# DLRM lookup, interaction and tower: one-hots of one table each, the sample products in smaller pieces, weights fetched by another queue

## What was changed

Four edits are made together. A one-hot instruction now makes the 256 columns of one table, where it made 512 columns of two. The products of a tile are made in four pieces of 8 groups (32 samples) where there were two of 16; each piece follows one block of the first tower layer or one half of a lookup. The one-hots of the next chunk are made behind the half lookups, ahead of the transposes of the second tile, and the transposes of the gathered rows of the second tile come behind all blocks of the first layer. In the fill, ScalarE's DMA queue fetches the tower's weights in place of SyncE's, with fetches placed in the list of steps; the ids of the first two tables come in a DMA of their own, and the first loads of SyncE's queue stand in another order. The last round has the same changes of order.

```diff
-GRAM_Q = 16
+GRAM_Q = 8
...
-        look_up = lambda p, chunk=0: of(chunk, "lookup", [p])
+        look_up = lambda p, h, chunk=0: (of(chunk, "lookup", [p], [h]) + onehots(
+            chunk * NEXT + DS * p + DS // 2 * h + RING, chunk * NEXT + DS * p + DS // 2 * (h + 1) + RING))
         looked_up = lambda p, chunk=0: of(chunk, "looked up", [p])
-        both = lambda p: look_up(p) + looked_up(p) + onehots(DS * p + RING, DS * (p + 1) + RING)
+        both = lambda p: look_up(p, 0) + look_up(p, 1) + looked_up(p)
...
-                 + both(3) + pairs[2:] + both(4)
-                 + layer1s[:2] + grams_of(0, 0) + layer1s[2:3] + grams_of(0, 1)
-                 + between(layer1s[3:] + rows_of(1, 0) + rows_of(1, 1) + rows_of(1, 2), samples_of(0, 0)))
-        AHEAD = look_up(0, 1) + onehots(NEXT + RING, NEXT + DS + RING)
-        FURTHER = look_up(1, 1)
-        ROUND = (START + AHEAD + grams_of(1, 0) + FURTHER + grams_of(1, 1) + looked_up(0, 1) + looked_up(1, 1)
-                 + between(onehots(NEXT + DS + RING, NEXT + 2 * DS + RING) + AFTER, samples_of(0, 1)))
+                 + both(3) + pairs[2:] + both(4))
+        for r in range(GR):
+            START += layer1s[r:r + 1] + grams_of(0, r)
+        ROWS = between(rows_of(1, 0) + rows_of(1, 1) + rows_of(1, 2), samples_of(0, 0))
+        AHEAD = []
+        for r in range(GR):
+            AHEAD += look_up(r // 2, r % 2, 1) + grams_of(1, r)
+        AHEAD += looked_up(0, 1) + looked_up(1, 1)
+        ROUND = START + ROWS + AHEAD + between(AFTER, samples_of(0, 1))
...
-        FIRST = (FILL + grams_of(0, 0) + of(0, "weights", range(2)) + rows_of(1, 0) + grams_of(0, 1)
-                 + of(0, "weights", range(2, 4)) + rows_of(1, 1)
-                 + between(of(0, "weights", range(4, 6)) + rows_of(1, 2), samples_of(0, 0))
-                 + AHEAD + grams_of(1, 0) + FURTHER + grams_of(1, 1) + looked_up(0, 1) + looked_up(1, 1)
-                 + between(onehots(NEXT + DS + RING, NEXT + 2 * DS + RING), samples_of(0, 1)))
+        FIRST = (FILL + grams_of(0, 0) + weights(0) + grams_of(0, 1) + weights(1) + fetch(2, 3) + grams_of(0, 2)
+                 + rows_of(1, 0) + grams_of(0, 3) + weights(2) + weights(3) + fetch(4, 5)
+                 + between(rows_of(1, 1) + weights(4) + weights(5) + rows_of(1, 2), samples_of(0, 0))
+                 + AHEAD + samples_of(0, 1))
...
-        LAST = (START + AFTER + grams_of(1, 0) + grams_of(1, 1)
-                + of(0, "layer1 step", [N_P], range(M1))
+        LAST = START + between(ROWS, AFTER)
+        for r in range(GR):
+            LAST += grams_of(1, r) + of(0, "layer1 step", [N_P], [r])
...
             load_idx(0, 0)
-            for n in range(3):
-                load_table(n)
-            load_idx(1, 0)
-            load_dense(0)
-            for n in range(3, NL):
+            load_table(0)
+            load_idx(1, 0)
+            load_table(1)
+            load_dense(0)
+            for n in range(2, NL):
                 load_table(n)
-
-            sp.wait_ge(raw_split, (NL - RAWS) // RAWS * RAWS + RAWS)
-            load_weights(0)
-            load_weights(1)
...
-            for n in range(2, len(WEIGHTS)):
-                sp.wait_ge(raw_w_split, n - 1)
-                load_weights(n)
...
-                for k in range(KD):
-                    made = nc.vector.tensor_scalar(onehot[:, step % RING, k, :, :], ids_bc[:, 2 * p:2 * p + 2, :],
+                for k, t in product(range(KD), range(2)):
+                    made = nc.vector.tensor_scalar(onehot[:, step % RING, k, t, :], ids_bc[:, 2 * p + t, :],
                                                    row_no[:, d * KD + k:d * KD + k + 1], None, ALU.is_equal)
...
+            def fetch_weights(i, n):
+                raw_part, _, _, src = WEIGHTS[n]
+                if n < 2:
+
+                    act.wait_ge(raw_split, (NL - RAWS) // RAWS * RAWS + RAWS)
+                else:
+                    act.wait_ge(raw_w_split, n - 1)
+                act.dma_start(raw_part, src).then_inc(raw_w_loaded[n % 2], 16)
```

More of the change, by code:

```diff
@@ L137, in dlrm_tower @@
         ids_bc_loaded = [sem(f"ids_bc_loaded{h}") for h in range(2)]
+        ids_bc_first = sem("ids_bc_first")
         onehot_made = sem("onehot_made")
@@ L197, in dlrm_tower @@
+        for r in range(GR):
[6 more added lines that the diff above has]
+        ROUND = START + ROWS + AHEAD + between(AFTER, samples_of(0, 1))
         split = lambda first, last: of(0, "split", range(first, last))
+        fetch = lambda *n: of(0, "fetch", n)
@@ L198, in dlrm_tower @@
         FILL = (onehots(0, 2) + split(0, 2) + onehots(2, RING) + split(2, 4)
                 + of(0, "dense vector") + of(0, "dense parts") + both(0) + split(4, 6) + both(1) + rows_of(0, 0)
-                + split(6, 8) + both(2) + rows_of(0, 1) + split(8, 10) + both(3) + both(4))
-        FIRST = (FILL + grams_of(0, 0) + of(0, "weights", range(2)) + rows_of(1, 0) + grams_of(0, 1)
-                 + of(0, "weights", range(2, 4)) + rows_of(1, 1)
-                 + between(of(0, "weights", range(4, 6)) + rows_of(1, 2), samples_of(0, 0))
-                 + AHEAD + grams_of(1, 0) + FURTHER + grams_of(1, 1) + looked_up(0, 1) + looked_up(1, 1)
-                 + between(onehots(NEXT + DS + RING, NEXT + 2 * DS + RING), samples_of(0, 1)))
+                + split(6, 8) + both(2) + rows_of(0, 1) + split(8, 10) + fetch(0, 1) + both(3) + both(4))
@@ L207, in dlrm_tower @@
+        weights = lambda n: of(0, "weights", [n])
+        FIRST = (FILL + grams_of(0, 0) + weights(0) + grams_of(0, 1) + weights(1) + fetch(2, 3) + grams_of(0, 2)
+                 + rows_of(1, 0) + grams_of(0, 3) + weights(2) + weights(3) + fetch(4, 5)
+                 + between(rows_of(1, 1) + weights(4) + weights(5) + rows_of(1, 2), samples_of(0, 0))
+                 + AHEAD + samples_of(0, 1))
         own = lambda steps: [(chunk + 1, *step) for chunk, *step in steps]
         late = samples_of(0, 1)
-        LAST = (START + AFTER + grams_of(1, 0) + grams_of(1, 1)
-                + of(0, "layer1 step", [N_P], range(M1))
-                + late[:ENDS[0]] + own(pairs[:1]) + late[ENDS[0]:ENDS[1]] + own(pairs[1:2])
+        LAST = START + between(ROWS, AFTER)
@@ L212, in dlrm_tower @@
+        for r in range(GR):
+            LAST += grams_of(1, r) + of(0, "layer1 step", [N_P], [r])
+        LAST += (
+                late[:ENDS[0]] + own(pairs[:1]) + late[ENDS[0]:ENDS[1]] + own(pairs[1:2])
                 + late[ENDS[1]:]
@@ L217, in dlrm_tower @@
         TR_USE = {tuple(at): n for n, at in enumerate(
-            [at for chunk, *at in FIRST if chunk == 0 and at[0] in ("lookup", "rows")])}
+            [at for chunk, *at in FIRST if chunk == 0 and at[0] in ("looked up", "rows")])}
         assert [at for ahead in (1, 0) for chunk, *at in ROUND
-                if chunk == ahead and at[0] in ("lookup", "rows")] == [list(at) for at in TR_USE]
+                if chunk == ahead and at[0] in ("looked up", "rows")] == [list(at) for at in TR_USE]
         assert len(TR_USE) == TRS and TRS % 2 == 0
@@ L245, in dlrm_tower, with ids_of @@
         HALVES = [(0, 6), (6, NL)]
-        def ids_of(h, chunk):
-            a, b = HALVES[h]
+        def ids_of(a, b, chunk):
             return lookup_ids[a:b, bass.ds(chunk * NCOL, NCOL)].unsqueeze(0).to_broadcast([P, b - a, NCOL])
@@ L256, in load_ids_bc @@
                 a, b = HALVES[h]
-                sp.dma_start(ids_bc[:, a:b, :], ids_of(h, chunk)).then_inc(ids_bc_loaded[h], 16)
+                sp.dma_start(ids_bc[:, a:b, :], ids_of(a, b, chunk)).then_inc(ids_bc_loaded[h], 16)
             def load_next_ids_bc(h, i):
@@ L282, in load_next_dense @@
                 load_dense(i + 1)
-            def load_weights(n):
-                raw_part, _, _, src = WEIGHTS[n]
-                sp.dma_start(raw_part, src).then_inc(raw_w_loaded[n % 2], 16)
             def load_table(n):
@@ L353, in _, with look_up @@
             pe.wait_ge(ident_ready, 1)
[L355 to L358, removed]
+            def look_up(i, p, h, first=False):
+                n = TR_USE["looked up", p]
+                if h == 0:
+                    pe.wait_ge(tr_evac, TRS * i + n + 1)
+                if h == 0 and first:
                     pe.wait_ge(raw_split, 2 * p + 2)
-                for d in range(DS):
+                for d in range(DS // 2 * h, DS // 2 * (h + 1)):
                     step = p * DS + d
@@ L380, in gram_products @@
                 if r == 0:
-                    vectors_at = TR_USE["lookup", LP - 1] if s == 0 else TR_USE["rows", 1, len(UNITS[1]) - 1]
+                    vectors_at = TR_USE["looked up", LP - 1] if s == 0 else TR_USE["rows", 1, len(UNITS[1]) - 1]
                     pe.wait_ge(tr_evac, TRS * i + vectors_at + 3)
@@ L510, in make_onehots @@
                 if p == 0 and d == 0:
-                    dve.wait_ge(ids_bc_loaded[0], 16 * (i + 1))
```

(17 more changed lines are left out.)

## The program it belongs to

```
ids: (2048, 26) int32; tbl_f: (1000 to 125000, 128) f32
e = stack([tbl_f[ids[:, f]] for f in range(26)], axis=1)
combined = concatenate([e, r_dense_x[:, None, :]], axis=1)      # (2048, 27, 128)
z = einsum('bfd,bgd->bfg', combined, combined)[:, triu_i, triu_j]  # 351 pairs
h = concatenate([z, r_dense_x], axis=1)
h = maximum(h @ W_top1 + b_top1, 0)     # 479 -> 512
h = maximum(h @ W_top2 + b_top2, 0)     # 512 -> 256
y = h @ W_top3                          # 256 -> 1
```

## The kernel as it stood

| | |
|---|---|
| median of 3 runs | 628.56 us (627.34 to 630.72) |
| the profiled execution's own time, and its span | 626.87 us, 625.1 us |
| busy: TensorE matmul, weight load | 394.2 us (63%), 357.4 us (57%) |
| busy: VectorE, ScalarE, GpSimd | 229.9 us (37%), 143.8 us (23%), 270.7 us (43%) |
| mean granted TensorE clock | 0.779 |
| one-hot, L525 (128x512) | 320, 487 ns each |
| gather issue on GpSimd, L340 | 256, 1054 ns each |
| copy of the products, L599 (128x416) | 32, 907 ns each |
| chain that ended last | TensorE 56%, issue 31% |

### One profiled run, no edit

One profiled execution on the slowest core, in us unless ns is written; L12 is line 12 of the kernel. 1 busy time (PEld: TensorE's weight loads), 2 busy tenths in 40 slices (PEclk: granted clock), 3 DMA queues, 4 the chain that ended last, 5 costly groups with the idle time before them and its releaser, 6 DMA issues.

```text
span 625.1 us, 15176 instructions
## 1 busy us (share of the span) xinstructions
PE 394.2 (63%) x6320; PEld 357.4 (57%) x6320; DVE 229.9 (37%) x837; ACT 143.8 (23%) x225; POOL 270.7 (43%) x263
## 2 busy tenths in 40 slices
PE   0872173875549664594827948299463976549967
PEld 0861062864439563593717927198352975449856
DVE  2990033550406422082402714046140650406242
ACT  1630040411104130150302313032120321104332
POOL 6887636083541716227170463605445073630000
PEclk9995566995759877697867969589595996859987
DMA  6732121031111201013010310103111040110000
GB/s 176 275 109 68 50 87 46 23 63 30 35 35 25 79 17 46 22 47 68 12 51 9 67 52 17 50 0 86 34 28 39 13 81 25 38 29 9 2 3 2
DMA packets 25384, 30.41 MB, mean 49 GB/s; under 512 B 7728, under 2 KB 19504, under 8 KB 25360
## 3 DMA queue, kind: packets, MB, share of 16 engines
q0 software_dynamic: 8192, 16.79, 9.9%
q1 hardware_dynamic: 15312, 12.61, 7.7%
q10 hardware_dynamic: 1856, 0.66, 0.7%
HBM read 30.03 MB, written 0.01 MB: 48 GB/s over the span
## 4 chain that ended last, share of the span: by engine, by line
PE 56%; issue 31%; another core or an unknown queue 5%; ACT 3%; POOL 3%; DMA 2%; DVE 0%; ACTq 0%; POOLq 0%
PE tr_ps L365 22%; PE gram_ps L390 15%; PE tr_ps L376 4%; PE tower_ps L412 4%; PE tower_ps L413 3%; PE tower_ps L414 3%; POOL rows L340 3%; ACT vecs L599 2%; PE tower_ps L408 2%; PE tower_ps L468 1%; DMA rows<-in_tbl,idx 1%; ACT work L602 1%; DMA raw_w<-in_w_rows 1%; PE tr_ps L412 0%
## 5 line engine op out<-in xcount | busy, mean ns | idle before, releaser
L340 POOL DMA_INDIRECT rows<-in_tbl,idx x256 | 269.9, 1054 | 282.8 <-PE tr_ps L376 205.4
L390 PE MATMUL gram_ps<-vecs 128*26 128x26 f32 x4096 | 97.4, 203 | 187.7 <-issue 177.9
L525 DVE TENSOR_SCALAR onehot<-ids_bc,row_no 128x512 fp32r<-128x512 int16 x320 | 136.4, 487 | 167.9 <-PE tr_ps L365 144.5
L390 PEld LDWEIGHTS gram_ps<-vecs 128*26 128x26 f32 x4096 | 70.5, 115 | 215.8 <-issue 211.5
L365 PE MATMUL tr_ps<-onehot,table_hi 128*128 128x256 f32 x640 | 169.5, 302 | 21.4 <-issue 17.6
L365 PE MATMUL tr_ps<-onehot,table_lo 128*128 128x256 f32 x640 | 164.5, 294 | 0.0
L365 PEld LDWEIGHTS tr_ps<-onehot,table_hi 128*128 128x128 f32 x640 | 131.2, 205 | 23.6 <-issue 18.7
L365 PEld LDWEIGHTS tr_ps<-onehot,table_lo 128*128 128x128 f32 x640 | 131.0, 205 | 0.0
L599 ACT ACTIVATE work<-gram_ps 128x416 f32<-128x416 f32 x32 | 29.0, 907 | 289.9 <-PE gram_ps L390 289.9
L599 ACT ACTIVATE vecs<-tr_ps 128x512 f32<-128x512 f32 (+1 forms) x80 | 68.4, 879 | 96.1 <-PE tr_ps L365 48.6
L540 DVE STREAM_TRANSPOSE work<-work 128x32 f32<-128x32 f32 x416 | 54.8, 194 | 38.0 <-issue 33.3
(11 more groups left out here) (55 smaller groups left out, 275.7 us busy)
## 6 DMA issues: line engine op xcount, KB each, us to landing
work<-in_lookup_tbl SPq DMA_DIRECT2D x8, 512.0 KB
rows<-in_tbl,idx POOLq DMA_INDIRECT x256
ids_bc<-in_lookup_ids SPq DMA_DIRECT2D x7, 384.0 KB
ids_bc<-in_lookup_ids SPq DMA_DIRECT2D x7, 256.0 KB
dense_next<-in_x_cols SPq DMA_DIRECT2D x8, 128.0 KB
raw_w<-in_lookup_tbl SPq DMA_DIRECT2D x2, 512.0 KB
raw_w<-in_w_rows SPq DMA_DIRECT2D x3, 256.0 KB
raw_w<-in_W_top SPq DMA_DIRECT2D x2, 256.0 KB
```

The costliest lines, as they stand in the source:

```text
L340: pool.indirect_dma_start(out=rows[s][:, f, :], out_offset=None, in_=tables[IN_SLOT[f]][:, :], in_offset=bass.IndirectOffsetOnAxis(ap=idx[ ...
L390: last = nc.tensor.matmul(out[j * SLOT:j * SLOT + FIELDS, k, :], vecs[:, sample, 0:FIELDS], vecs[:, sample, 1:VECS], start=True, stop=True)
L525: made = nc.vector.tensor_scalar(onehot[:, step % RING, k, :, :], ids_bc[:, 2 * p:2 * p + 2, :], row_no[:, d * KD + k:d * KD + k + 1], Non ...
```

## Timing with the edit

Run time went up by 2.6%.

The kernel after takes 647.03 us (median of 10 runs, 640.61 to 650.46) beside 629.09 us before (10 runs, 626.73 to 635.78): ratio 1.0258, 95% interval 1.0212 to 1.0304. It is 18 us slower.

A forecast was written before the change was run, and what follows sets the result against it. TensorE's instruction stream, slowed during gathers, was taken to bound the rounds. Moved tower matmuls (0 to +6 us), VectorE and copy gains (0 to -7) and the fill (-1 to -2) summed to about -1.5 us: 627 us, range 616 to 639.

The forecast's parts named there:

- What bounds a round: Rounds of about 75 us: two gather stretches plus TensorE's work between them, with TensorE slowed during gathers; unchanged by the change.
- Why it crawls: While GpSimd gathers, TensorE's instructions arrive late behind the gathers' traffic: 11 matmuls in 2 us in place of 19.
- Two narrow one-hots cost about one wide: VectorE's one-hots: two of 256 columns take about what one of 512 took, 487 ns.
- A piece of products ahead of the second block: In the first tower layer: a few more tower matmuls left until after the gathers, 0 to 1 us a round, 0 to +6 us.
- The gains: Savings in the rounds, 0 to -7 us, and in the fill, -1 to -2 us.
- VectorE's earlier one-hots: One-hots ready before the second tile's transposes; with the shorter last copy up to 1 us a round, 0 to -7 us.
- the shorter last copy: Last copy of products about half of 0.9 us; with the earlier one-hots up to 1 us a round, 0 to -7 us.
- the earlier fetch of the weights: In the fill: mostly hides the 3.3 us wait for the weights, but gathers set the time there too; -1 to -2 us.
- The strongest way to the other side: Narrow one-hots cost 0.15 us more in 20 steps a round, lookups bound by VectorE: about 643 us; slower side 0.29.

## Review

### Why the prediction was wrong

The forecast was 627 us, within a per cent of no change; the kernel takes 647.03 us, 18 us more than before (ratio 1.0258). Point by point:

- **What bounds a round.** The prediction said that a round is two stretches of gathers plus what TensorE does between them, and that TensorE crawls during the gathers. That holds: without the gathers of the later chunks the kernel before takes 379.07 us, and a round 40.1 us in place of 75.
- **Why it crawls.** It said that TensorE's instructions arrive late behind the gathers' traffic. The trace shows no late fetch of instructions. Over the 34 us of the first tile's gathers and what follows (350 to 384 us), the DMA view of the kernel before has packets of two queues only (queue, kind: packets, MB, share of 16 engines):

```profile
q1 hardware_dynamic: 1311, 0.59, 12.1%
q0 software_dynamic: 512, 1.05, 11.2%
```

  The page's two queues of instructions move 19 packets (0.31 MB) and 5 packets (0.04 MB) in the whole run, none of them there. The Trainium skill, Runtime: NRT & Kernel Launch, section Instruction fetch mechanics, says that instructions are fetched in blocks of 16 KiB by a DMA queue of the sequencer's own; the trace agrees, since 0.31 MB in 19 packets are 16 KB each. The other engines crawl as well: with wide one-hots and the rest of the change a copy of ScalarE began 9.5 us after the lookup that it reads had ended, in the kernel after 14.7 us (371.7 to 386.44 us), and there VectorE's one-hots had gaps of 6.25 and 7.27 us. Between the fetch and the engine something may still hold them up; what the engines share that the gathers take was not found.
- **Two narrow one-hots cost about one wide.** This step failed. In the kernel after, 16 narrow ones took 4.29 us where 8 wide ones took 3.26 us before, and the page gives 185.1 us against 136.4 us in all. The Trainium skill, VectorE: DVE Perf Modes, section The TRN2 errata — SBUF-src ops pay a fixed extra latency per instruction, says that VectorE's operations on SBUF pay a fixed cost for each instruction; the trace agrees, with 362 ns for half the width of 487 ns. Narrow one-hots alone on the kernel before made it 638.9 us (ratio 1.0163), where the prediction had put them at nothing.
- **A piece of products ahead of the second block moves a few matmuls, 0 to 1 us a round, 0 to 6 us in all.** The mechanism was right and its size was wrong: 13 us in all. With wide one-hots and the rest of the change the kernel took 642.07 us (1.0207); with two blocks put ahead of the first piece again as well, 628.92 us (1.0005). The products wait for ScalarE's copy of the last lookup, which comes 9.5 us late during the gathers. Whatever stands behind that wait runs after the gathers. In the trace the second block's move costs 2.9 us a round (GpSimd idle for 15.62 us and not 12.70 before the second tile's gathers).
- **The gains.** VectorE's earlier one-hots, the shorter last copy and the earlier fetch of the weights gave nothing that shows: with them, wide one-hots and the order of blocks as before, the ratio is 1.0005. That kernel is 1.7 us ahead by 160 us (gathers that start at 158.43 and not at 160.15 us), about what the prediction gave the fetch, but has lost the lead by the last round (534.22 and 533.96 us). At full pace, with the gathers of the later chunks left out, a round of the kernel after is about 1.2 us longer.
- **The strongest way to the other side**, narrow one-hots that cost 0.15 us more in each of 20 steps a round, gave 643 us, close to what came. The extra work is larger, 0.26 us a step (4.29 and 3.26 us for the four steps of a lookup), but the rival had it cost time by lookups that wait for VectorE. In the middle rounds they don't: matmuls of the third lookup are 0.12 us apart in both kernels, and no lookup of the kernel after waits for a one-hot from 150 to 560 us. The cost comes with the crawl instead, so that the number comes near is luck.

The main cause of the measured 18 us: the change leaves TensorE with more to do once the first tile's gathers end, and the second tile's gathers wait for it, 3.7 us a round in the profiled executions. Two of its parts do this, each sufficient by itself for most of it, so they don't add up. The last two columns are for the middle rounds of the profiled executions: how many of the first layer's 48 tower matmuls are left when the first tile's gathers end, and how long GpSimd is then idle.

| one-hots | blocks ahead of the first piece | ratio to the kernel before | tower matmuls left | GpSimd idle, us |
|---|---|---|---|---|
| the kernel before | | 1 | 24 | 12.0 to 12.7 |
| wide | two | 1.0005 | 24 | 12.4 to 13.6 |
| wide | one | 1.0207 | 36 | 14.6 to 15.7 |
| narrow | two | 1.026 | 40 to 43 (first round 24) | 14.3 to 16.5 |
| narrow | one (the change as made) | 1.0258 | 36 to 40 | 15.7 to 17.6 |

The last four have the small pieces, the half lookups and the new queues. With narrow one-hots TensorE crawls from the end of the last lookup on and has run one block or less when the gathers end; with wide ones it gets through the lookup and the first block, and then stands in front of the piece. Either way the second block and all or nearly all of the products come afterwards. So putting back the blocks alone changed nothing (647.87 us), putting back wide one-hots alone little (642.07 us), and both together gave 628.92 us. On the kernel before each costs less: narrow one-hots alone 1.0163, one block alone ahead of its larger first piece 1.0105.

Open is why the crawl sets in earlier with narrow one-hots. In the fill it starts at about 26 us with them and at 45 without, and VectorE then stands for up to 12 us at a time, so it isn't their own time alone. Twice as many instructions, or twice as many accesses of VectorE while the gathers run, would both fit. So would the gathers' own pace, for it differs too. In the fill of the kernel before GpSimd had started 18 gathers by 36.6 us, single ones taking 3.10 and 5.93 us while VectorE worked without a gap; with narrow one-hots alone it had started 25. In the round from 350 us of the kernel before seven gathers of the first tile took 1.15 to 1.24 us while the wide one-hots were made; in the kernel after all took 0.94 or 0.95. None of the three was tried. Narrow one-hots cost a round 0.5 to 2.1 us with the old order and pieces, and 2 to 3 us with the other parts of the change and two blocks ahead (647.87 and 628.92 us). With the old order and pieces one gather took 4.7 us in most middle rounds and TensorE ran at full pace for longer; what held that gather up is open too.

### What to carry to other kernels

Where a background transfer slows every engine, look at each wait on another engine in that stretch: the order of work ahead of the wait decides what is got through while the transfer runs, and what is put behind it is paid in full afterwards. When two parts of a change lead to the same wait, undo both together before you acquit either: one undone alone gave back nothing here, the other a fifth at most (1.0258 to 1.0207, with intervals that overlap), both gave back all. And price an instruction cut in two from a fixed part and a part by width, never as half.

### What the runs showed of the hardware

- GpSimd's indirect gathers (16 for a tile, on average 1.25 to 1.36 us apart in most rounds) slow the compute engines of the core: once the crawl had set in, TensorE mostly got through 1 to 25 matmuls in 2 us where it had 19 large ones at full pace, ScalarE started a copy 9.5 to 14.7 us after its input, and VectorE's one-hots had gaps of 6 to 7 us. Without the later chunks' gathers a round fell from 75 us to 40.1 us and the mean granted clock rose from 0.779 to 0.966.
- The crawl does not start with the first gather: in the middle rounds TensorE kept its full pace for 7 to 14 us of the first tile's gathers, depending on the kernel, and for 2 to 5 us of the second tile's.
- Idle time of TensorE in that stretch costs little by itself: in the kernel before with one block ahead of the products it stood for 6.7 to 12 us, and GpSimd's idle time grew by about 2 us. What counts is how much is left when the gathers end.
- A gather took 0.95 us of GpSimd by itself, but 1.15 to 1.24 us beside wide one-hots, and up to 5.93 us in the fill while VectorE worked without a gap.
